# Pairwise products of a recommendation model, four samples per matmul: padded slots and on-chip packing against unpadded slots and packing through DRAM

### What does this kernel compute?

```python
e = jnp.stack([tbl_0[ids[:, 0]], ..., tbl_26[ids[:, 26]]], axis=1)      # (2048, 27, 128)
xactions = jnp.einsum('bfd,bgd->bfg', e, e)
z = xactions[:, _TRIL_I, _TRIL_J]                                       # tril_indices(27, k=-1): 351 pairs
h = jnp.concatenate([z, dense_ctx], axis=1)
h = jnp.maximum(h @ W_top1 + b_top1, 0.0)
h = jnp.maximum(h @ W_top2 + b_top2, 0.0)
y = h @ W_top3
```

### Which lines change?

A product now takes 108 stationary columns (four samples of 27 features, no padding) and the result is 108x104. One PSUM bank holds four products; there are three such banks in turn. A whole bank, 108x416, is copied in one instruction to `z`, even banks by ScalarE and odd ones by VectorE; the off-diagonal blocks are copied with it. SyncE stores the four diagonal blocks of `z` to DRAM, waits for them, and reads the pairs back from DRAM into `packed` in 12 transfers of spans of 13 entries and one of the rest. In the last chunk GpSimd carries half of the second tile's transfers. The layers' sums have a PSUM bank of their own, so the waits between layers and selects are gone, and the layers stand elsewhere in the order of steps. The order of samples on the host follows.

```diff
-SLOT = 32
 QUAD = 4
-MS = SLOT * (QUAD - 1) + NF
-GROUP = 32
+NQ = CHUNK // QUAD
+MS = QUAD * NF
+BANK_QUADS = 4
+BANKS = NQ // BANK_QUADS
+G_RING = 3
...
+SPAN = 13
+KPARTS = [(0, 9), (9, 18), (18, 26)]
...
+STEPS = [("select", 0), ("select", 1), ("turn0", 0), ("select", 2), ("turn0", 1), ("select", 3), ("turn0", 2),
+         ("select", 4), ("turn0", 3), ("select", 5), ("turn0", 4), ("layer1", 0), ("select", 6), ("turn1", 0),
+         ("layer1", 1), ("turn1", 1), ("select", 7), ("turn1", 2), ("select", 8), ("turn1", 3), ("layer2", 0),
+         ("turn1", 4)] + PRODUCTS[0:10] + [("layer3", 0)] + PRODUCTS[10:]
...
+ONE_HOT_AFTER = [3, 9, 15]
+LAST_BY_SYNC = [(0, 1, 2, 3), (0, 1)]
+LAST_BY_POOL = [(), (2, 3)]
...
-        feats = sb("feats", [P, CHUNK, SLOT])
-        blocks = sb("blocks", [P, NF - 1, CHUNK])
+        feats = sb("feats", [P, CHUNK, NF])
+        z = sb("z", [P, QUAD * NG1 * NQ])
...
-        ps_g = ps("ps_g", [P, 2, 2, 512])
-        ps_m = [ps_s[:, n, CHUNK:2 * CHUNK] for n in range(2)]
+        ps_g = ps("ps_g", [P, G_RING, 512])
+        ps_m = ps("ps_m", [P, 2, CHUNK])
+        z_dram = nc.dram_tensor("z_dram", (QUAD, NF * NG1, NQ), F32, kind="Internal").ap()
...
+        def store_z(eng, to, of, s, done):
+            eng.dma_start(to[s].rearrange("(f g) u -> f g u", g=NG1), of[s * NF:(s + 1) * NF, s]).then_inc(done, 16)
...
+        def load_spans(eng, to, at, of, c, s, done):
+            r0, r1 = KPARTS[c]
+            nu = of.shape[2]
+            spans = of[s, NF * r0:NF * r1, :].rearrange("(r e) u -> r e u", e=NF)[:, 0:SPAN]
+            eng.dma_start(to[0:SPAN * (r1 - r0), c, at + s * nu:at + (s + 1) * nu], spans).then_inc(done, 16)
...
             def pack(k):
                 at_least(sp, l1_made, 2 * k)
...
-                for run in RUNS:
-                    sp.dma_start(*pack_run(packed, run, slice(0, CHUNK))).then_inc(packed_ready, 16)
+                for s in range(QUAD):
+                    store_z(sp, z_dram, z_whole, s, z_stored)
+                sp.wait_ge(z_stored, 16 * QUAD * (k + 1))
+                for c in range(KC):
+                    for s in range(QUAD):
+                        load_spans(sp, packed, 0, z_dram, c, s, packed_ready)
+                load_rest(sp, packed, slice(0, CHUNK), z_dram, packed_ready)
...
-                    out = ps_g[0:MS, n % 2, u // 4, (u % 4) * QUAD * (NF - 1):(u % 4 + 1) * QUAD * (NF - 1)]
-                    mm = pe.matmul(out, four.rearrange("p s f -> p (s f)")[:, 0:MS], four[:, :, 0:NF - 1],
-                                   start=True, stop=True)
+                    out = ps_g[0:MS, n % G_RING, u * QUAD * NG1:(u + 1) * QUAD * NG1]
+                    mm = pe.matmul(out, four.rearrange("p s f -> p (s f)"), four[:, :, 1:NF], start=True, stop=True)
...
-            for s in samples:
-                wide = ps_g[SLOT * s:SLOT * s + NF, n % 2, :, 0:4 * QUAD * (NF - 1)]
-                src = wide.rearrange("p b (u t g) -> p b u t g", u=4, t=QUAD)[:, :, :, s, :]
-                dst = blocks[0:NF, :, n * GROUP:(n + 1) * GROUP].rearrange(
-                    "p g (b u t) -> p b u t g", b=2, u=4)[:, :, :, s, :]
-                last = copy(dst, src)
+            src = ps_g[0:MS, n % G_RING, 0:BANK_QUADS * QUAD * NG1].rearrange("p (u a) -> p a u", u=BANK_QUADS)
+            copy(to[0:MS, :, :, u0:u0 + BANK_QUADS].rearrange("p s g u -> p (s g) u"), src).then_inc(done, 1)
```

More of the change, by code:

```diff
@@ L51 @@
 RP_PARTS = [(0, 112), (112, RP)]
-SLOT = 32
 QUAD = 4
-MS = SLOT * (QUAD - 1) + NF
-GROUP = 32
-GROUPS = TILE // GROUP
+NQ = CHUNK // QUAD
+NQ_TILE = TILE // QUAD
+MS = QUAD * NF
+NG1 = NF - 1
+BANK_QUADS = 4
+BANKS = NQ // BANK_QUADS
+BANKS_TILE = BANKS // TILES
+G_RING = 3
 NT = -(-NG // 4)
 PAIRS = NF * (NF - 1) // 2
-PACKED = PAIRS + NF // 2
+SPAN = 13
 DENSE = 16
@@ L63 @@
 N1, N2 = H1 // P, H2 // P
-CONTRACT = PACKED + DENSE
-KC = -(-CONTRACT // P)
-DENSE_AT = PACKED % P
+KPARTS = [(0, 9), (9, 18), (18, 26)]
+KC = len(KPARTS)
+DENSE_ROWS = [(0, 11), (11, 16), (16, 16)]
+REST = KC - 1
+KROWS = [SPAN * (r1 - r0) + d1 - d0 + SPAN * (c == REST)
+         for c, ((r0, r1), (d0, d1)) in enumerate(zip(KPARTS, DENSE_ROWS))]
+DENSE_DMAS = sum(d1 > d0 for d0, d1 in DENSE_ROWS)
+READS = [QUAD + (d1 > d0) + (c == REST) for c, (d0, d1) in enumerate(DENSE_ROWS)]
+assert max(KROWS) <= P and DENSE_ROWS[-1][1] == DENSE
 def is_first(k):
     return isinstance(k, int) and k == 0
-def is_last(k):
-    return isinstance(k, int) and k == CHUNKS - 1
 TURNS = [(s, min(4, NG - s)) for s in range(0, NG, 4)]
@@ L81, in sets_through @@
     return sum(t <= i for t, _, _ in SETS)
-PRODUCTS_1 = [("product", 4), ("product", 5), ("product", 6), ("product", 7)]
+PRODUCTS = [("product", n) for n in range(BANKS)]
 STEPS_0 = [("select", 0), ("select", 1), ("select", 2), ("turn0", 0), ("select", 3), ("turn0", 1), ("select", 4),
            ("turn0", 2), ("select", 5), ("turn0", 3), ("select", 6), ("turn0", 4), ("turn1", 0), ("select", 7),
-           ("turn1", 1), ("select", 8), ("turn1", 2), ("product", 0), ("product", 1), ("turn1", 3), ("product", 2),
-           ("product", 3), ("turn1", 4)] + PRODUCTS_1
+           ("turn1", 1), ("select", 8), ("turn1", 2)] + PRODUCTS[0:3] + [("turn1", 3)] + PRODUCTS[3:6] + [
+           ("turn1", 4)] + PRODUCTS[6:]
 STEPS = [("select", 0), ("select", 1), ("turn0", 0), ("select", 2), ("turn0", 1), ("select", 3), ("turn0", 2),
[L92 to L100, removed]
+         ("select", 4), ("turn0", 3), ("select", 5), ("turn0", 4), ("layer1", 0), ("select", 6), ("turn1", 0),
+         ("layer1", 1), ("turn1", 1), ("select", 7), ("turn1", 2), ("select", 8), ("turn1", 3), ("layer2", 0),
+         ("turn1", 4)] + PRODUCTS[0:10] + [("layer3", 0)] + PRODUCTS[10:]
+STEPS_LAST = STEPS[:-BANKS - 2] + PRODUCTS[0:6] + [("layer3", 0)] + PRODUCTS[6:8] + [("turn1", 4)] + PRODUCTS[8:] + [
               ("last1", 0), ("last2", 0), ("last3", 0), ("last1", 1), ("last2", 1), ("last3", 1)]
+assert STEPS[-BANKS - 2] == ("turn1", 4)
 assert NT <= 5 and NS % SET_RING == 0 and all(ROWS[f] % RP == 0 for f in SELECTED)
@@ L105, with entries @@
 assert N1 + N2 <= N_SELECTED and N1 == 4
[L108 to L127, removed]
+def entries(c):
+    r0, r1 = KPARTS[c]
+    return [NF * r + e for r in range(r0, r1) for e in range(SPAN)] + [SPAN + e for e in range(SPAN) if c == REST]
+assert sorted(tuple(sorted((a // NG1, a % NG1 + 1))) for c in range(KC) for a in entries(c)) == [
+    (f, g) for f in range(NF) for g in range(f + 1, NF)]
+PACKS = 16 * sum(READS)
+ONE_HOT_AFTER = [3, 9, 15]
+assert len(ONE_HOT_AFTER) == AHEAD
+LAST_BY_SYNC = [(0, 1, 2, 3), (0, 1)]
+LAST_BY_POOL = [(), (2, 3)]
 def steps(k):
@@ L173, in dlrm_program @@
         ps_r = ps("ps_r", [P, 512])
-        ps_g = ps("ps_g", [P, 2, 2, 512])
-        ps_m = [ps_s[:, n, CHUNK:2 * CHUNK] for n in range(2)]
-        assert sum(BLOCKS) <= 512 and 2 * CHUNK == 512
-        ps_last1 = [[ps_t[:, n, :] for n in range(N1)], [ps_g[:, n // 2, n % 2, 0:TILE] for n in range(N1)]]
+        ps_g = ps("ps_g", [P, G_RING, 512])
+        ps_m = ps("ps_m", [P, 2, CHUNK])
+        assert sum(BLOCKS) <= 512
+        z_dram = nc.dram_tensor("z_dram", (QUAD, NF * NG1, NQ), F32, kind="Internal").ap()
+        z_last = [nc.dram_tensor(f"z_last{j}", (QUAD, NF * NG1, NQ_TILE), F32, kind="Internal").ap()
+                  for j in range(TILES)]
+        z_whole = z[:].rearrange("p (s g u) -> p s g u", s=QUAD, g=NG1)
+        z_half = [z[:, j * QUAD * NG1 * NQ_TILE:][:, 0:QUAD * NG1 * NQ_TILE].rearrange(
+            "p (s g u) -> p s g u", s=QUAD, g=NG1) for j in range(TILES)]
+        ps_last1 = [[ps_t[:, n, :] for n in range(N1)],
+                    [ps_g[:, n, 0:TILE] for n in range(G_RING)] + [ps_m[:, 0, 0:TILE]]]
         ps_last2 = [[ps_s[:, j, n * TILE:(n + 1) * TILE] for n in range(N2)] for j in range(TILES)]
@@ L204, in dlrm_program @@
         products_made = sem("products_made")
-        blocks_by_act = sem("blocks_by_act")
-        blocks_by_dve = sem("blocks_by_dve")
+        z_by_act = sem("z_by_act")
+        z_by_dve = sem("z_by_dve")
+        z_stored = sem("z_stored")
         packed_ready = sem("packed_ready")
-        last_by_sync = [[sem(f"last_by_sync{j}_{c}") for c in range(KC)] for j in range(TILES)]
+        z_last_stored = [sem(f"z_last_stored{j}") for j in range(TILES)]
+        z_last_by_pool = [sem(f"z_last_by_pool{j}") for j in range(TILES)]
+        last_ready = [[sem(f"last_ready{j}_{c}") for c in range(KC)] for j in range(TILES)]
         last_by_pool = [[sem(f"last_by_pool{j}_{c}") for c in range(KC)] for j in range(TILES)]
@@ L226, in at_least, with load_dense, load_rest @@
                 eng.wait_ge(semaphore, value)
-        def pack_run(to, run, cols):
-            g, n, c, p = run
-            return (to[p:p + 2 * n, c, cols], blocks[g + 1:NF, g:g + 2, cols])
+        def store_z(eng, to, of, s, done):
```

(172 more changed lines are left out.)

14 lines of the change are left out of this document (5 added, 9 removed).

### What does the profiler show before the change?

How to read it: one execution, slowest core, us unless ns; L and a number is a source line. 1 busy time by engine, 2 the same in 40 slices (tenths; PEclk the granted TensorE clock), 3 DMA queues, 4 the chain that set the end, 5 groups by cost and what they waited for, 6 DMA issues and landing times.

```text
span 449.2 us, 8403 instructions
## 1 busy us (share of the span) xinstructions
PE 384.5 (86%) x2984; PEld 363.8 (81%) x2984; DVE 273.5 (61%) x310; ACT 215.2 (48%) x406; POOL 285.0 (63%) x313
## 2 busy tenths in 40 slices
PE   0055888998999899998999899998999899998896
PEld 0054888987999789987999789987999789987795
DVE  1089858961789328971789328971789328961441
ACT  2036656653456435653456435653456435653451
POOL 6778777777777777777766777377746777000040
PEclk9999999999999999999999999999999999999999
DMA  2599972379223852335222432267122631100010
GB/s 72 145 253 243 200 124 69 83 76 142 54 62 80 118 91 53 81 77 140 53 64 70 125 81 53 53 79 137 52 52 67 128 80 53 41 6 1 1 28 8
DMA packets 26519, 38.09 MB, mean 85 GB/s; under 512 B 7304, under 2 KB 20348, under 8 KB 26505
## 3 DMA queue, kind: packets, MB, share of 16 engines
q1 hardware_dynamic: 16969, 18.86, 24.1%
q0 software_dynamic: 9536, 19.04, 16.3%
HBM read 34.89 MB, written 0.01 MB: 78 GB/s over the span
## 4 chain that ended last, share of the span: by engine, by line
PE 69%; DVE 8%; issue 6%; ACT 6%; SPq 5%; DMA 5%; DVEq 0%
PE ps_g L366 18%; PE ps_s L338 16%; PE ps_s L340 15%; PE ps_s L381 9%; PE ps_s L390 5%; DMA table_raw<-tbl_dram 5%; DVE blocks L489 4%; SPq L259 4%; PE ps_t L350 4%; ACT feats L495 3%; DVE one_hot L580 3%; ACT h L532 1%; PE ps_s L398 1%; SPq L282 1%; DVE table_lo L634 1%
## 5 line engine op out<-in xcount | busy, mean ns | idle before, releaser
L303 POOL DMA_INDIRECT gathered<-tbl_dram,ids_now x288 | 277.9, 965 | 102.7 <-issue 83.5
L580 DVE TENSOR_TENSOR one_hot<-ids_rep,ps_r 125x1280 fp32r<-125x1280 int32 (+1 forms) x144 | 179.6, 1302 | 28.7 <-PE ps_s L340 27.9
L338 PE MATMUL ps_s<-one_hot,table_hi 125*128 125x256 f32 x624 | 158.7, 293 | 37.1 <-DVE one_hot L580 28.2
L338 PEld LDWEIGHTS ps_s<-one_hot,table_hi 125*128 125x128 f32 x624 | 120.1, 192 | 41.1 <-issue 38.6
L340 PE MATMUL ps_s<-one_hot,table_lo 125*128 125x256 f32 x624 | 152.8, 283 | 0.0
L489 DVE COPY blocks<-ps_g 27x208 f32<-27x208 f32 x128 | 73.9, 577 | 95.0 <-PE ps_g L366 93.4
L366 PE MATMUL ps_g<-feats 128*123 128x104 f32 x1024 | 117.6, 272 | 12.3 <-ACT feats L495 7.5
L366 PEld LDWEIGHTS ps_g<-feats 128*123 128x123 f32 x1024 | 113.5, 188 | 16.5 <-issue 12.4
L340 PEld LDWEIGHTS ps_s<-one_hot,table_lo 125*128 125x128 f32 x624 | 120.2, 193 | 0.0
L495 ACT ACTIVATE blocks<-ps_g 27x208 f32<-27x208 f32 x128 | 74.8, 584 | 84.7 <-PE ps_g L366 83.9
L495 ACT ACTIVATE feats<-ps_t 128x512 f32<-128x512 f32 (+1 forms) x80 | 82.3, 1029 | 1.2 <-PE ps_t L350 1.1
(11 more groups left out here) (30 smaller groups left out, 67.5 us busy)
## 6 DMA issues: line engine op xcount, KB each, us to landing
ids_rep<-ids_selected_dram SPq DMA_DIRECT2D x24, 384.0 KB, 7.8
gathered<-tbl_dram,ids_now POOLq DMA_INDIRECT x288, 3.5
table_raw<-tbl_dram SPq DMA_DIRECT2D x6, 448.0 KB
table_raw<-tbl_dram SPq DMA_DIRECT2D x3, 560.0 KB
w_sb<-w_dram SPq DMA_DIRECT2D x2, 256.0 KB
w_sb<-w_dram SPq DMA_DIRECT2D x1, 512.0 KB
packed<-blocks SPq DMA_DIRECT2D x7, 52.0 KB
packed<-blocks SPq DMA_DIRECT2D x7, 48.0 KB
```

What stands on the lines that cost most here:

```text
L303: pool.indirect_dma_start(gathered[:, j, s, :], None, tables[GATHERED[s]], bass.IndirectOffsetOnAxis(ids_now[:, j, s:s + 1], 0),).then_inc ...
L338: pe.matmul(ps_s[:, i % 2, 0:CHUNK], table_hi[:, rows, :], picks, start=(first + b == 0), stop=False)
L580: dve.tensor_tensor(one_hot[:, at % SET_RING, 0:n * CHUNK].rearrange("p (b s) -> p b s", b=n), ids_rep[0:RP, i, :].unsqueeze(1).broadcast_ ...
```

### What were the times without the change?

| | before |
|---|---|
| median of 3 runs | 451.9 us (451.25 to 453.89) |
| profiled execution, its own time | 451.35 us |
| its span in the trace | 449.2 us |
| busy share PE / DVE / ACT / POOL | 86% / 61% / 48% / 63% |
| granted TensorE clock, mean | 0.996 |
| mean of one one-hot on VectorE (line 580) | 1302 ns |
| mean of one select matmul (lines 338, 340) | 293 and 283 ns |
| transfers issued by SyncE: share of the 16 DMA engines | 24.1% |
| gathers issued by GpSimd: share of the 16 DMA engines | 16.3% |

### What was predicted before the run?

The prediction took GpSimd's gathers (45.2 us per chunk) and two-hop packing as limits: a 46.5 us period instead of 50.1 gives 25 us over seven periods, the end loses 3, product stages give 3 to 4: 427 us, range 412 to 443.

### Did it help?

Run time went up by 2.0%.

The changed kernel took 461.07 us (median of 4 runs, 460.32 to 462.09), against 451.99 of the kernel before in the same runs: ratio 1.0196, 95% interval 1.0159 to 1.0233. It is slower by about 9 us; the forecast was 427 us. All ratios compare fast runs alone; only the kernel with the first layer put back had slow runs, two of five (436.62 and 440.33 us), and its median of 431.97 us counts them.

The account below looks back on a forecast made before the run.

Parts of the forecast that it names:

- The products' stage gets 4 to 5 us shorter: Products' stage of each chunk: TensorE waits for ScalarE's and VectorE's copies; fewer, larger copies shorten it by 4 to 5 us.
- The bank of its own for the layers' sums takes off about 2 us: Layers: own bank removes most selects' wait for the relu, about 1 us per chunk, and a like wait before layer one.
- the sum of 6 to 7 us per chunk: Per-chunk gain: products' stage 4 to 5 us shorter, plus the two waits removed by the layers' own bank.
- Packing is 18.5 us where about 14 lie free: Between last product and first layer: four stores, landing, thirteen loads, landing take 18.5 us where about 14 lie.
- the discount: Packing's issues: if DRAM transfers issue in half of 0.87 us each, the two hops just fit.
- GpSimd's gathers set a floor of 45.2 us per chunk: GpSimd: 36 gathers per chunk at 1.255 us each; no period goes below 45.2 us.
- The end loses about 3 us: End of the kernel: packing's two hops lie open there, costing about 3 us.
- The shorter first and last product stages give 3 to 4 us: First and last product stages: being shorter, they give 3 to 4 us.
- The strongest way to slower: Packing: small DRAM rows drain slowly, over 21 us; every chunk waits 7 or more, 460 us; slower had chance 0.08.

### Why was the prediction wrong?

The main cause of the 461 us: packing through DRAM takes 17.3 to 18.5 us from the last product to the first layer, and the change also moves the first layer forward, so that TensorE has only 13.75 us of other work for that time (16.4 us lay there before). It waits 29.9 us in seven chunks. While it waits the granted clock falls from 1.00 to 0.50 (2.4 to 1.2 GHz), and the first half of the first layer then takes 4.5 to 5.5 us where the second takes 2.6. With only the first layer put back to its old place in the order the kernel took 431.97 us (0.948 of the time before, where the change has 1.020); the wait was 11.9 us, and the clock fell at the first layer in only one of the seven chunks. With the DRAM hop (stores, their landing, loads from DRAM) taken out of the first seven chunks and the early place kept it took 419.29 us (0.927). With either part alone the change was a gain; together they made the loss.

Point by point:

- *The products' stage gets 4 to 5 us shorter because TensorE waits there for copies.* It got 3.0 us shorter (15.2 to 12.25 us), mostly for another reason. The prediction counted 64 TensorE instructions of 0.114 us per chunk, 7.3 us. The page shows 1024 for eight chunks, so 128: each fp32 product is two instructions. 128 x 0.114 = 14.6 of the 15.2 us were TensorE's own work, and waiting was 0.6. The gain came from the pitch, the time from one product instruction to the next: 0.114 to 0.095 us, which is 2.4 us per chunk; that the forecast of this step came near is luck. The Trainium skill says on its page "FP8 and Floating Point Precision", section "TensorE Precision Notes", that true FP32 is four passes through the array. The trace agrees: six products of the first layer take 2.60 us, 0.433 us each for 256 columns, about four 2.4 GHz clocks per column.
- *The bank of its own for the layers' sums takes off about 2 us.* This is borne out by the waits: TensorE's waits for the relu (6.5 us) and ahead of the first layer (4.8 us) are gone, 1.6 us per chunk over seven. In the kernel without the DRAM hop the period, from one chunk's products to the next one's, is 44.9 against 50.45 us before. The 5.5 us gained are 3.0 of the products' stage and 2.5 of the rest, so the sum of 6 to 7 us per chunk, without packing, was close.
- *Packing is 18.5 us where about 14 lie free, but if transfers from DRAM issue in half the time, it just fits; period 46.5 us.* This is the step that failed. 18.5 and 13.75 us were what one chunk measured; the discount was not. Twelve loads from DRAM cost 0.76 us each to issue, hardly less than the 0.81 of the same inside SBUF. That the sum was right is partly luck: the loads' issues took 9.2 us and not 11.3, but the stores with their landing 6.7 and not 5.4, and the last copy of 0.6 us, which the sum left out, came on top. The four stores were cheap to issue (2.2 to 2.6 us), but their landing took 4.2 to 5.2 us, not 1.9. And what follows a wait had no price at all: nine unused matmuls in each wait kept the clock at 1.00 and made the kernel 12 us faster (449.15 us). The Trainium skill describes this on the page "TensorE: Matmul & The Clock Gate", section "HAM oscillation — how this bites in real kernels": waits for DMA between bursts of matmuls let the clock drop, and each burst starts slow. This trace agrees, once per chunk. The period was 51.1 us. Over the seven periods 25 us less were forecast and 7.8 more came (350.2 to 358.0 us): 33 of the 34 us between forecast and result.
- *GpSimd's gathers set a floor of 45.2 us per chunk.* This held to within a few tenths in the mean: without the DRAM hop the period is 44.9 us (44.3 to 45.9 in single chunks), 41% of the chain is gathers, and GpSimd waits only 3.1 us for fresh indices (19.2 before).
- *The end loses about 3 us.* It lost 8.6: the time from the last product to the end went from 15.6 to 24.2 us. The first half's stores and thirteen loads, all on SyncE, keep its first layer from running through until 443.9 us (it started at 433.5 before), and the second half's layers stand behind it.
- *The shorter first and last product stages give 3 to 4 us.* They gave more: 3.4 us in the first (16.2 to 12.8) and 6.2 in the last (20.5 to 14.3), of which 3.5 only because the second layer moved out of it.
- *The strongest way to slower, packing so long that every chunk waits 7 us, 460 us.* The place was right; that the time was right too is in part luck, as the composition was not: 4.3 us of wait and about 2 of slow clock, with packing at 18.5 us rather than over 21.

### What carries over to other kernels?

When a change lengthens a chain that hides behind an engine's other work, compare the chain's length with that work at the place where the consumer will now stand; here the consumer's place alone decided between a gain of 5% and a loss of 2%. Where the rows give both numbers (18.5 against 14 us), take the difference as the cost and add what the engine's clock loses by idling, rather than hope that the issues get cheaper. Before calling a stage bound by waits, check the instruction count of the page: an fp32 matmul is two instructions here.

### What did the runs show of the hardware?

- The pitch of an fp32 product was 0.114 us with 123 stationary columns and 0.095 with 108, both with 104 moving columns. The layout of the operands changed too (slots of 32 or of 27 features), so which of the two does it was not shown. The Trainium skill's page "TensorE: Matmul & The Clock Gate", section "LDWEIGHTS (loading the stationary operand)", gives a weight load a time in proportion to its columns, by estimate 102 and 90 ns. The trace is near that in busy time per load, 111 and 97 ns (113.5 and 98.9 us for 1024); the single loads overlap and last 188 and 175 ns.
- A copy of 108x416 from PSUM took 517 ns on ScalarE and 591 on VectorE, where one of 27x208 with single elements 1 KB apart had taken 584 and 577: twice the elements per partition in about the same time, with runs of 16 bytes in the destination. Which of the two shapes' differences does it was not tried.
- With the first layer put back, waits of TensorE of 1.3 to 1.8 us left the clock at 1.00, and one of 2.8 us was followed by 0.50. In the changed kernel all seven waits, of 3.6 to 4.7 us, were followed by a first layer at 0.50 for most of its first half.
- Four stores of 175.5 KB to DRAM took 5.6 to 6.7 us from the first issue until the last had landed, four of 87.8 KB 3.2 us.
